# Second layer's projections, self values and GEGLU's products from three one-pass products of split operands; buffers shared to make room

**Trace summary.** The page is one execution under the profiler, slowest core; times in us unless marked ns, Lnnn a source line. Parts: engine busy times, 40 slices in busy tenths (PEclk is TensorE's granted clock), DMA queues, the critical chain, the costliest instruction groups (busy, mean ns, idle before and its releaser), DMA issues.

```text
span 486.2 us, 6993 instructions
## 1 busy us (share of the span) xinstructions
PE 470.5 (97%) x2782; PEld 266.5 (55%) x2782; DVE 244.4 (50%) x476; ACT 249.7 (51%) x349; POOL 204.2 (42%) x182
## 2 busy tenths in 40 slices
PE   7999898999999999999999999999999999999897
PEld 4655554355555554554544765555485555654496
DVE  2766635565644454457546444425635346431663
ACT  3754563455557256556544535556425575436623
POOL 5550101046773785435445535772316333245010
PEclk9999999999999999999999999999999999999999
DMA  8700000000000000010000002000001000000001
GB/s 250 252 0 1 2 1 0 1 0 1 1 0 1 1 1 0 1 32 2 0 1 0 1 1 75 2 1 1 0 1 44 2 0 1 2 0 1 0 1 43
DMA packets 7855, 8.88 MB, mean 18 GB/s; under 512 B 560, under 2 KB 6128, under 8 KB 7824
## 3 DMA queue, kind: packets, MB, share of 16 engines
q1 hardware_dynamic: 7824, 8.44, 5.5%
HBM read 7.92 MB, written 0.52 MB: 17 GB/s over the span
## 4 chain that ended last, share of the span: by engine, by line
PE 90%; DVE 4%; ACT 4%; issue 1%; DMA 1%; SPq 0%; DVEq 0%
PE PV L697 17%; PE ST L677 14%; PE ST L631 7%; PE M L643 7%; PE ST L680 5%; PE M L750 4%; PE ST L632 4%; PE ST L619 4%; PE DEN L712 3%; PE ST L657 3%; ACT PT L1246 2%; PE M L787 1%; PE ST L806 1%; PE ST L339 1%; PE ST L372 1%
## 5 line engine op out<-in xcount | busy, mean ns | idle before, releaser
L1084 POOL TENSOR_TENSOR psums<-PT 128x1024 f32<-128x1024 f32 (+1 forms) x32 | 76.4, 2387 | 151.3 <-ACT PT L1246 151.3
L1246 ACT ACTIVATE PT<-ST 128x1024 f32<-128x1024 f32 (+1 forms) x96 | 98.0, 1024 | 41.9 <-PE ST L680 38.5
L677 PE MATMUL ST<-R 64*128 64x512 f32 (+1 forms) x576 | 112.0, 405 | 0.0
L1562 DVE TENSOR_REDUCE maxw<-M 128x1 f32<-128x512 f32 x128 | 82.5, 686 | 47.1 <-PE M L643 43.8
L697 PE MATMUL PV<-PT,V 128*64 128x512 f32 (+1 forms) x384 | 89.5, 601 | 0.0
L1088 POOL TENSOR_TENSOR psums<-psums,PT 128x1024 f32<-128x1024 f32 x32 | 75.5, 2359 | 2.5
L677 PEld LDWEIGHTS ST<-R 64*128 64x128 f32 (+1 forms) x576 | 64.9, 171 | 15.6 <-ACT PT L1246 6.4
L643 PE MATMUL M<-R 64*128 64x512 f32 (+1 forms) x256 | 68.0, 350 | 1.3 <-DVE AT L1589 0.7
L643 PEld LDWEIGHTS M<-R 64*128 64x128 f32 x256 | 38.7, 184 | 35.0 <-issue 22.3
L697 PEld LDWEIGHTS PV<-PT,V 128*64 128x64 f32 (+1 forms) x384 | 24.7, 136 | 53.9 <-issue 53.0
L1254 ACT ACTIVATE AT<-PV 128x512 f32<-128x512 f32 x32 | 19.1, 598 | 63.2 <-PE PV L697 63.2
(11 more groups left out here) (225 smaller groups left out, 621.1 us busy)
## 6 DMA issues: line engine op xcount, KB each, us to landing
Wq<-in_wq SPq DMA_DIRECT2D x2, 512.0 KB, 6.2
Wo<-in_wo SPq DMA_DIRECT2D x2, 512.0 KB, 6.0
xnT<-in_xT SPq DMA_DIRECT2D x2, 256.0 KB, 3.5
psums<-in_sel SPq DMA_DIRECT2D x1, 512.0 KB, 6.0
X<-in_x SPq DMA_DIRECT2D x1, 512.0 KB, 7.0
w<-in_w SPq DMA_DIRECT2D x2, 256.0 KB, 7.1
Wv<-in_wv SPq DMA_DIRECT2D x1, 512.0 KB, 7.7
Wk<-in_wk SPq DMA_DIRECT2D x1, 512.0 KB, 7.1
```

Source lines behind the costliest of these rows:

```text
L677: ins = pe.matmul(u[0:ph.KC, h, :], R[head(h), g % 3, part_k, 1, k], R[head(h), g % 3, part_q, 0, :], start=(n == 0), stop=False)
L1084: ins = pool.tensor_tensor(s, p[:, 0], p[:, 1], ALU.add)
L1246: act.activation(PT1[0:ph.KC, g % 2, c], bank(("st", g, c))[0:ph.KC, :, :], ACT.Exp, scale=HD ** -0.5).then_inc(ph.exp, 1)
L1562: ins = dve.tensor_reduce(maxw[:, g % 2, c, HD * h:HD * h + 1], m[:, :], AX, ALU.max, negate=True)
```

**Old kernel.**

| | before |
|---|---|
| median of 3 runs | 487.02 us (486.44 to 488.58) |
| profiled execution: time, span | 488.04 us, 486.2 us |
| TensorE (PE) busy | 470.5 us (97%) |
| VectorE (DVE), ScalarE (ACT), GpSimd (POOL) busy | 244.4, 249.7, 204.2 us |
| PE's share of the chain that ended last | 90% |
| PE busy, 125 to 200 us (self stage) | 74.94 of 75 us |
| PE busy, 335 to 450 us (cross stage) | 111.92 of 115 us |
| GpSimd, sum of 128 x 1024 f32 (L1084) | 2387 ns mean, x32 |
| granted TensorE clock | full in every slice |

**Task.**

```python
def _attn(xq, xc, Wq, Wk, Wv, Wo, bo):
    q = (xq @ Wq).reshape(B, N, HEADS, D_HEAD)
    k = (xc @ Wk).reshape(B, S, HEADS, D_HEAD)
    v = (xc @ Wv).reshape(B, S, HEADS, D_HEAD)
    scores = jnp.einsum('bnhd,bshd->bhns', q, k) * D_HEAD ** (-0.5)
    attn = jax.nn.softmax(scores, axis=-1)
    out = jnp.einsum('bhns,bshd->bnhd', attn, v).reshape(B, N, HEADS * D_HEAD)
    return out @ Wo + bo

x = _L0_xattn_ref(x, ctx_768, ...)                                # first layer: 16 heads of 8, FFN with GELU
x = _attn(_ln(x, g1, b1), _ln(x, g1, b1), Wq1, Wk1, Wv1, Wo1, bo1) + x    # self attention
x = _attn(_ln(x, g2, b2), context, Wq2, Wk2, Wv2, Wo2, bo2) + x           # cross attention
h = _ln(x, g3, b3) @ Wp + bp                                              # Wp is 128 x 1024
a, gate = jnp.split(h, 2, axis=-1)
x = a * jax.nn.gelu(gate, approximate=False) @ Wf + bf + x
```

**Change tried.** The layer-normed features are held as a leading part `xh` and a trailing part `xl`, both fp32r, and the weights of the self projections and values, the cross queries and GEGLU likewise; each f32 product with them becomes three fp32r products added up in PSUM (`three`). Cross keys and values stay f32 products. GpSimd splits the first three weights ahead of the second layer; ScalarE and VectorE split `wq2` at pair 12 and `wp` at pair 23. ScalarE writes the features twice (f32 and leading part) and VectorE subtracts. The ring of partial sums goes from four to three, and `O`, `XC`, `w1`, `w2`, `wp`, `wf` and the whole weights move into other buffers, so some loads come later.

```diff
+NS = 3
-        O = sb("O", [P, NT, D])
-        XC = sb("XC", [P, NT, D])
+        xh = sb("xh", [P, B * N], F32R)
+        xl = sb("xl", [P, B * N], F32R)
-        Wq = sb("Wq", [D, INNER])
+        Wq = sb("Wq", [D, 2, INNER], F32R)
...
-        psums = sb("psums", [P, 4, 2, N])
+        psums = sb("psums", [P, NS, 2, N])
+        O = psums[:, 2, :, :].rearrange("p h (t d) -> p (h t) d", d=D)
+        XC = xnT[:, :].rearrange("p (t d) -> p t d", d=D)
+        wp = V[:, TB, :]
+        whole1 = PT[:, 0, 5:7, :], PT[:, 1, 5:7, :], PT[:, :, 7, :]
...
-        VALUES = {6: (0, TB), 7: (0, TB + 2), 9: (1, 0), 10: (1, 1), 12: (1, 2), 13: (1, 3)}
-        SPREADS = {9: (None, 0), 10: (None, 1), 11: (2, 3), 18: (None, 0), 19: (1, 2), 20: (3, None),
+        VALUES = {6: (0, TB), 7: (0, TB + 2), 8: (1, 0), 9: (1, 1), 10: (1, 2), 11: (1, 3)}
+        SPREADS = {9: (None, 0), 10: (None, 1), 11: (None, 2), 12: (3, None), 18: (None, 0), 19: (1, 2), 20: (3, None),
...
+            def three(dst, stationary, moving):
+                for n, (v, w) in enumerate(((0, 0), (1, 0), (0, 1))):
+                    ins = pe.matmul(dst, stationary[v], moving[w], start=(n == 0), stop=(n == 2))
+                return ins
...
             def project(g):
+                    pe.wait_ge(xl_done[0 if ph is self_att else 1], b + 1)
                 u = claim(("proj", g), ph.lo, i + 1)
-                pe.matmul(u[:, 0, :], Wq[:, j * P:(j + 1) * P], xnT[:, b * N:(b + 1) * N], start=True, stop=True)
-                pe.matmul(u[:, 1, 0:ph.NK], wk[:, j * P:(j + 1) * P], src[:, b * ph.NK:(b + 1) * ph.NK],
-                          start=True, stop=True).then_inc(ph.proj, 1)
+                k, n = slice(j * P, (j + 1) * P), slice(b * N, (b + 1) * N)
+                x = xh[:, n], xl[:, n]
+                wq = Wq if ph is self_att else Wv
+                three(u[:, 0, :], (wq[:, 0, k], wq[:, 1, k]), x)
+                if ph is self_att:
+                    ins = three(u[:, 1, :], (Wk[:, 0, k], Wk[:, 1, k]), x)
+                else:
+                    ins = pe.matmul(u[:, 1, 0:S], Wk2[:, k], ctxT[:, b * S:(b + 1) * S], start=True, stop=True)
+                ins.then_inc(ph.proj, 1)
...
-                        ins = pe.matmul(u[:, v, HN * w:HN * (w + 1)], wp[:, at:at + P], xnT[:, queries_of(half)],
-                                        start=True, stop=True)
+                        ins = three(u[:, v, HN * w:HN * (w + 1)], (Wk[:, 0, at:at + P], Wk[:, 1, at:at + P]),
+                                    (xh[:, queries_of(half)], xl[:, queries_of(half)]))
...
+            def split_weights(key, w, whole):
+                pool.wait_ge(ld["w" + key], 16)
+                lead, trail = (w[:, k, :].rearrange("p (a n) -> p a n", a=2) for k in range(2))
+                link(pool.tensor_copy(lead, whole))
+                pool.tensor_tensor(trail, whole, lead.bitcast(F32), ALU.subtract).then_inc(split_w[key], 1)
+            for k, key in enumerate(("q1", "k1", "v1")):
+                split_weights(key, (Wq, Wk, Wv)[k], whole1[k])
...
-                s = psums[0:ph.KC, g % 4]
+                s = psums[0:ph.KC, g % NS]
-                if g >= 4:
-                    old, o = pair(g - 4)
+                if g >= NS:
+                    old, o = pair(g - NS)
                     pool.wait_ge(old.den, o // 2 + 1)
...
+            def trailing_features(n, b, part=None):
+                count = b + 1 + (part or 0)
+                dve.wait_ge(full_done1[n - 1], count)
+                dve.wait_ge(xn_done[n], count)
+                k = slice(b * N, (b + 1) * N) if part is None else queries_of(part)
+                dve.tensor_tensor(xl[:, k], xnT[:, k], xh[:, k].bitcast(F32), ALU.subtract).then_inc(xl_done[n - 1], 1)
```

More of the change, by code:

```diff
@@ L58, in build @@
         X = sb("X", [P, NT, D])
-        O = sb("O", [P, NT, D])
-        XC = sb("XC", [P, NT, D])
         xnT = sb("xnT", [P, B * N])
-        Wq = sb("Wq", [D, INNER])
-        Wk = sb("Wk", [D, INNER])
-        Wv = sb("Wv", [D, INNER])
+        xh = sb("xh", [P, B * N], F32R)
+        xl = sb("xl", [P, B * N], F32R)
+        Wq = sb("Wq", [D, 2, INNER], F32R)
+        Wk = sb("Wk", [D, 2, INNER], F32R)
+        Wv = sb("Wv", [D, 2, INNER], F32R)
         Wo = sb("Wo", [P, PAIRS, D])
[L66 to L69, removed]
+        w12 = sb("w12", [P, 2 * FF])
         R = sb("R", [P, 3, 2, 2, N], F32R)
@@ L95, in build @@
         selflat = psums[:, 0, :, :].rearrange("p h n -> p (h n)")
-        wo0 = psums[:, 3, 1, 0:D]
+        wo0 = work[:, 1, N // 2:N // 2 + D]
+        O = psums[:, 2, :, :].rearrange("p h (t d) -> p (h t) d", d=D)
+        XC = xnT[:, :].rearrange("p (t d) -> p t d", d=D)
+        w1 = w12[:, 0:FF]
+        w2 = w12[:, FF:2 * FF].rearrange("p (m d) -> p m d", m=4)
+        Wv2 = w12[0:C, :]
+        Wk2 = w12[0:C, :]
+        wp = V[:, TB, :]
+        wf = V[:, TB + 1, 0:FF].rearrange("p (m d) -> p m d", m=4)
+        whole1 = PT[:, 0, 5:7, :], PT[:, 1, 5:7, :], PT[:, :, 7, :]
         Vflat = V[:, :, :].rearrange("p t n -> p (t n)")
         V0all = Vflat[:, 0:1280]
-        V0last = PT[:, 0, 5:7, :].rearrange("p c n -> p (c n)")
+        V0last = O.rearrange("p t d -> p (t d)")
         V0cells = V0all.rearrange("p (k u w) -> p k u w", u=4, w=16)
@@ L215, in build @@
         var_done = [sem(f"var_done{i}") for i in range(4)]
+        split_w = {k: sem(f"split_{k}") for k in ("q1", "k1", "v1", "q2", "wp")}
+        high_w = {k: sem(f"high_{k}") for k in ("q2", "wp")}
+        full_done1 = [sem(f"xfull{i}_done") for i in range(3)]
+        xl_done = [sem(f"xl{i}_done") for i in range(3)]
         rs_done = [sem(f"rs_done{i}") for i in range(4)]
@@ L608, in _ @@
             scores0(7, 2)
+            def three(dst, stationary, moving):
+                for n, (v, w) in enumerate(((0, 0), (1, 0), (0, 1))):
+                    ins = pe.matmul(dst, stationary[v], moving[w], start=(n == 0), stop=(n == 2))
+                return ins
             def values(n, t, among_maxima=False):
-                r, src, w = (P, xnT, Wv) if n == 0 else (SC, ctxT, Wv[0:C, :])
+                r = P if n == 0 else SC
+                if n == 0:
+                    pe.wait_ge(split_w["v1"], 1)
+                    pe.wait_ge(xl_done[0], t // TB + 1)
                 if among_maxima:
@@ L617, in values @@
                     u = both[:, 0, :], both[:, 1, :]
+                k = slice(t * r, (t + 1) * r)
                 for v in range(2):
-                    ins = pe.matmul(u[v][0:r], src[:, t * r:(t + 1) * r], w[:, v * N:(v + 1) * N], start=True, stop=True)
+                    c = slice(v * N, (v + 1) * N)
+                    if n == 0:
+                        ins = three(u[v], (xh[:, k], xl[:, k]), (Wv[:, 0, c], Wv[:, 1, c]))
+                    else:
+                        ins = pe.matmul(u[v][0:r], ctxT[:, k], Wv2[:, c], start=True, stop=True)
                 ins.then_inc(v_done[n], 1)
@@ L624, in project @@
                 ph, i = pair(g)
-                wk, src = (Wk, xnT) if ph is self_att else (Wk[0:C, :], ctxT)
                 b, j = i // PAIRS, i % PAIRS
                 if j == 0:
-                    loaded(*(("wq1", "wk1") if ph is self_att else ("wq2", "wk2")))
+                    if ph is self_att:
+                        pe.wait_ge(split_w["q1"], 1)
+                        pe.wait_ge(split_w["k1"], 1)
+                    else:
+                        pe.wait_ge(split_w["q2"], 1)
+                        loaded("wk2")
                     pe.wait_ge(xn_done[1 if ph is self_att else 2], b + 1)
+                    pe.wait_ge(xl_done[0 if ph is self_att else 1], b + 1)
                 u = claim(("proj", g), ph.lo, i + 1)
-                pe.matmul(u[:, 0, :], Wq[:, j * P:(j + 1) * P], xnT[:, b * N:(b + 1) * N], start=True, stop=True)
-                pe.matmul(u[:, 1, 0:ph.NK], wk[:, j * P:(j + 1) * P], src[:, b * ph.NK:(b + 1) * ph.NK],
-                          start=True, stop=True).then_inc(ph.proj, 1)
+                k, n = slice(j * P, (j + 1) * P), slice(b * N, (b + 1) * N)
+                x = xh[:, n], xl[:, n]
+                wq = Wq if ph is self_att else Wv
+                three(u[:, 0, :], (wq[:, 0, k], wq[:, 1, k]), x)
+                if ph is self_att:
+                    ins = three(u[:, 1, :], (Wk[:, 0, k], Wk[:, 1, k]), x)
+                else:
+                    ins = pe.matmul(u[:, 1, 0:S], Wk2[:, k], ctxT[:, b * S:(b + 1) * S], start=True, stop=True)
+                ins.then_inc(ph.proj, 1)
             def head_max(g, c, h):
@@ L711, in denominators @@
                 for q in range(4):
-                    ins = pe.matmul(DEN[32 * q:32 * q + 32, :], denw[0:ph.KC, j // 2, :], psums[0:ph.KC, (g - 1 + q // 2) % 4, q % 2, :],
+                    ins = pe.matmul(DEN[32 * q:32 * q + 32, :], denw[0:ph.KC, j // 2, :], psums[0:ph.KC, (g - 1 + q // 2) % NS, q % 2, :],
                                     start=(j == 1), stop=(j == PAIRS - 1))
```

(85 more changed lines are left out.)

**After the run.** Run time went down by 1.2%.

The kernel took 481.6 us, the median of four runs (480.58 to 483.17), against 486.97 us of the kernel before in the same comparison. The ratio is 0.9879 (95% interval 0.986 to 0.9897): 5.4 us faster. In a later comparison, over five further runs, the ratio was 0.9886 (0.9868 to 0.9904). The forecast was 475 us, between 469 and 483; the time lies inside, near the upper end.

A forecast was written before the change was run, and what follows sets the result against it. TensorE was taken to bound the changed stages, with cost read as spacing on the chain of waits. Savings of 10 to 15.6 and about 1 us, less about 1 and 1 to 2, gave about 12: 475 us, between 469 and 483.

The forecast's parts named there:

- The price of a product: Products of 512 columns: 0.86 us in f32, 0.72 or 0.64 us as three one-pass products, saving 0.14 to 0.22 us.
- The first step that failed: Before the first projection, ScalarE's two feature writes and VectorE's subtraction were to give back about 1 us.
- something that could make the kernel slower: Ring waits swallow the shorter products and added splits hold projections at every batch border: about 490 us, chance 0.08.
- The second: GEGLU: eight gated 512-column products save 0.14 to 0.22 us each; sixteen 256-column products at the end about 1 us.
- The third: 48 projections, 16 self values and 8 gated products, all on the chain, were to save 10 to 15.6 us.
- The wait on the exponentials: Cross stage: ScalarE's 1.03 us exponential must end before the transposes take its bank; shorter projections uncover 1 to 2 us.
- GpSimd's six splits: On GpSimd, about 2.4 us each, they fit into its idle 21.10 us and cost nothing.
- the smaller ring of three sums: The reduced ring of partial sums was said to have slack; no cost was given for it.

**Why the prediction was right or wrong.**

The direction was right and the size was wrong: 475 us was forecast, about 12 us less than before, and the kernel took 481.6 us, 5.4 us less. The main cause of the gain is the self stage: its shorter products took 5.43 us off the trace. The main reason why it is not 12 us is that the work of splitting stands on the chain of waits in places where the forecast put it at nothing (1.64 us at the border between the batches of the cross stage, 0.46 us at the end). Shorter products that turned into waits come next.

**The price of a product was right.** An f32 product of 512 columns was put at 0.86 us and three one-pass products at 0.64 to 0.72, a saving of 0.14 to 0.22 us. The trace shows 0.695 and 0.165. The Trainium skill (FP8 and Floating Point Precision, TensorE Precision Notes) gives true FP32 four passes; three quarters of 0.86 us would be 0.645 us, an estimate by that count. The trace's 0.695 is longer, and the measurement decides.

**Where it held.** In the self stage the products lie on the chain with TensorE busy throughout (74.94 of 75 us from 125 to 200 us, before and after). From the first weighted sum (one for each pair of heads) to the 15th there are 34 self products and the first cross one. This stretch became 5.43 us shorter in the trace without a lower clock, 0.155 us each. Its first five distances from one weighted sum to the next, which hold two products each and nothing that moved, became 0.29 to 0.34 us shorter each. This is the main cause of the measured gain, and it is almost all of it. No run put the self products back; the trace shows it pair by pair.

**The first step that failed: the added split work was priced at the start alone ("about 1 us").** That term was right: the first projection moved from 2.57 to 3.41 us behind the start of the exponential ahead of it, 0.84 us. But the border of the batches in the cross stage, where the features of the second batch are normed and split, was named only as something that could make the kernel slower. It stands in no term of the sum, and neither does the end. The border cost 1.64 us: with the cross queries in f32 and their split work left out as well, the distance of the weighted sums there fell from 9.42 to 7.77 us, where the kernel before had 7.76. By the timeline, the second write of the features keeps the PSUM bank that the next scores need, and the subtraction comes behind VectorE's maxima; the two were not left out one by one. At the end it was 0.46 us: with GEGLU's products back in f32 and the splits kept, the sixteen last products took 7.60 us where they had taken 7.14.

**The second: GEGLU's products were taken at their spacing.** Forecast were 1.1 to 1.8 us for eight products and about 1 us for the sixteen last, of 256 columns. With all of them back in f32 the last stretch was 1.20 us longer, 0.22 of it from the sixteen, since between their halves TensorE stands 1.04 us (0.44 with f32) for a bank that is freed behind the load of GELU's table and the first gates. In the changed kernel the sixteen became longer than before: 7.38 us against 7.14.

**The third: all 72 products were taken to lie on the chain.** Fourteen of them stand ahead of the first weighted sum, eight of these for the self values. From the exponential ahead of the first projection to that sum the time fell by 0.6 us in all seven traces with the change, where fourteen savings of 0.165 less the 0.84 us of splitting would be 1.5. In the value products' place VectorE's maxima, and the transposes that wait for VectorE, stand on the chain, 3.24 us apart where the products had been 3.10 us apart before.

**The wait on the exponentials was foreseen.** In the cross stage ScalarE's exponential must end before the transposes may take its bank, and the forecast took 1 to 2 us off for it. With the queries back in one f32 product and all else kept, pairs of heads that nothing else stands beside kept their 6.13 us from one weighted sum to the next, and the stage lost 0.98 us where fifteen products at 0.165 us are 2.5: up to 1.5 us went into waits. With the exponentials cut to three quarters such a pair took 5.92 us with three passes and 6.05 with the f32 product, and the products' gain over the stage rose from 0.98 to 1.64 us. So at least 0.66 us of it was this wait; with three passes the shorter exponentials still ended last, and what took the rest was not tried. Together with the border the cross stage became 0.94 us longer: 1.64 of split work, less 0.98 from the products, and 0.28 elsewhere, nearly all of it in the one distance where `wp` is split.

Added up, 72 products at 0.165 us and 1 us for the last sixteen would be 12.9 us. From that go 0.84 us at the start, 1.5 for waits in the cross stage, 2.1 for splits that were not priced (1.64 and 0.46), and about 1.1 on GEGLU. That leaves 7.4 us, against 5.80 between the spans of 486.2 and 480.4. The other 1.6 are about 0.9 at the start, 0.35 in the self stage (0.155 in place of 0.165 for each of 35 products) and the 0.28 of the cross stage.

**What was right beside it.** GpSimd's six splits took 34.16 to 44.72 us in its idle time and cost nothing, and none of GpSimd's waits in the trace is for a place in the smaller ring of three sums.

By stages, for the changed kernel's trace without a lower clock: 0.57 us from the start, 5.43 from the self stage, minus 0.94 in the cross stage, 0.74 from GEGLU and the end.

What stays open: the first weighted sum stood at 107.22 to 108.42 us in seven traces of kernels that are the same up to there. That spread of 1.2 us lies ahead of the last exponential before the first projection, and its cause was not looked for. Whether the 0.28 us of the cross stage comes from the split of `wp`, which stands there, or from a moved buffer was not tried.

**What to carry to other kernels.**

A gain per instruction counts only where that engine's next instruction is released by its own work. Look at what ends last just behind the shortened piece, in each stage: here the same product was worth 0.155 us of 0.165 in one stage and nothing in eight of fifteen pairs of the next; in such a pair ScalarE finished only 0.12 us before TensorE went on. Price the added work at each place where data changes hands (the start, each border of a batch, the end), and not once for the kernel; splitting an operand as here also makes its source bank stay occupied for the second write. Where the shortened piece gains less than its preparation costs, leave it as it was: in the cross stage the shorter queries gave 0.98 us and their splitting cost 1.64.

**What the runs showed of the hardware.**

The granted clock fell in some executions of the changed kernel and of its variants, by the mean clock of each run: 0.996 in one of four and in one of five of the changed kernel, 0.993 to 0.996 in three of six with f32 cross queries, 0.996 in one of four without the cross split work and in one of five with f32 GEGLU products. In eighteen executions of the kernel before that were taken beside them it was 1.000 each time. In the one trace that has it, TensorE had stood 1.28 us; in the two fully busy microseconds from 372 to 374 us the granted clock was 0.50 (the 1.2 GHz level), and from 376 us on it was full again. A projection's three passes took 1.51 us there in place of 0.96, and the border 10.82 us in place of 9.25. The same stop stood in the other trace at a clock of 1.00. What decides it was not tried, and one execution without the cross stage's stop had it too.
